# Attention and expert layer on 8 cores: the keys of a score group side by side, and the expert sort spread over earlier slots

**Profile.** How to read it: one execution, slowest core, us unless ns; L and a number is a source line. 1 busy time by engine, 2 the same in 40 slices (tenths; PEclk the granted TensorE clock), 3 DMA queues, 4 the chain that set the end, 5 groups by cost and what they waited for, 6 DMA issues and landing times.

```text
span 1496.7 us, 43432 instructions; the slowest of 8 cores (1484.5 to 1496.7 us)
## 1 busy us (share of the span) xinstructions
PE 1385.9 (93%) x15354; PEld 968.6 (65%) x15354; DVE 842.8 (56%) x1373; ACT 693.9 (46%) x1194; POOL 882.9 (59%) x575
## 2 busy tenths in 40 slices
PE   3589999999999999999999999999964789999998
PEld 2377777777777777777777777777743444554444
DVE  5256666666656666666556666666668533333333
ACT  2245665655555665665555555555511122222221
POOL 9346666565666666565665655556525446666665
PEclk9579999999999999999999999999975799999999
DMA  9945877778787878778788644444447399999997
GB/s 170 165 122 108 197 167 173 166 171 180 163 188 163 189 168 179 170 168 181 161 191 167 177 115 132 134 129 135 115 129 212 127 237 187 186 191 181 177 171 123
DMA packets 295387, 245.72 MB, mean 164 GB/s; under 512 B 223086, under 2 KB 228206, under 8 KB 295184
## 3 DMA queue, kind: packets, MB, share of 16 engines
q1 hardware_dynamic: 195824, 170.04, 40.5%
q0 software_dynamic: 96992, 72.90, 34.0%
q10 hardware_dynamic: 2368, 0.01, 0.1%
HBM read 133.01 MB, written 121.14 MB: 170 GB/s over the span
## 4 chain that ended last, share of the span: by engine, by line
PE 67%; DVE 12%; issue 7%; DMA 6%; POOL 3%; ACT 3%; DVEq 0%; another core or an unknown queue 0%; ACTq 0%; SPq 0%; POOLq 0%
PE DB L530 13%; PE SB L603 10%; PE DB L586 8%; PE DB L753 6%; PE DB L541 4%; PE SB L753 4%; PE AVB L633 4%; PE DB L565 3%; PE TB L512 3%; DVE VST L963 3%; DMA WupV<-Wup 2%; PE DB L575 2%; ACT xnT L790 2%; DMA LO<-xh,idx 2%; PE AVB L753 2%
## 5 line engine op out<-in xcount | busy, mean ns | idle before, releaser
L272 POOL TENSOR_TENSOR P<-P,R 128x512 bf16<-128x512 bf16 x128 | 134.3, 1049 | 454.3 <-DVE R L953 454.3
L530 PE MATMUL DB<-xnT,WqS 128*128 128x256 bf16 x2048 | 248.5, 276 | 11.3 <-DMA WqS<-Wq 8.4
L586 PE MATMUL DB<-WoutS,OST 128*128 128x512 bf16 x1024 | 251.3, 390 | 0.7 <-DVE X L936 0.7
L530 PEld LDWEIGHTS DB<-xnT,WqS 128*128 128x128 bf16 x2048 | 197.3, 99 | 39.2 <-issue 15.4
L603 PE MATMUL SB<-Kx,Qx 68*64 68x64 bf16 x2048 | 204.5, 369 | 0.0
L603 PEld LDWEIGHTS SB<-Kx,Qx 68*64 68x64 bf16 x2048 | 179.3, 268 | 24.9 <-issue 16.7
L927 DVE TENSOR_TENSOR Qx<-DB,bqc 128x512 bf16<-128x512 f32 x128 | 88.5, 691 | 183.0 <-PE DB L530 182.3
L586 PEld LDWEIGHTS DB<-WoutS,OST 128*128 128x128 bf16 x1024 | 99.7, 100 | 113.0 <-issue 12.3
L369 POOL DMA_INDIRECT out<-Rr,idx x71 | 113.4, 1597 | 93.2 <-DVE Rr L1137 54.6
L266 POOL TENSOR_TENSOR LO<-XN,HI 128x1024 bf16<-128x1024 f32 x64 | 148.0, 2313 | 22.4 <-ACT HI L784 22.0
L278 POOL TENSOR_TENSOR X<-X,XN 128x1024 f32<-128x1024 f32 x64 | 160.9, 2514 | 0.0
(11 more groups left out here) (149 smaller groups left out, 2201.2 us busy)
## 6 DMA issues: line engine op xcount, KB each, us to landing
X<-x SPq DMA_DIRECT2D x32, 1024.0 KB, 7.0
out<-X SPq DMA_DIRECT2D x64, 512.0 KB, 4.4
xh<-HI SPq DMA_DIRECT2D x64, 256.0 KB, 3.7
vrow<-VST SPq DMA_DIRECT2D x64, 256.0 KB, 3.5
V<-vrow SPq DMA_DIRECT2D x128, 128.0 KB, 3.4
WXS<-ew POOLq DMA_DIRECT2D x64, 256.0 KB, 5.6
WeT<-WXS SPq DMA_DIRECT2D x64, 256.0 KB, 4.3
WeS<-WeT SPq DMA_DIRECT2D x64, 256.0 KB, 5.3
```

The source lines that it names most:

```text
L272: g.tensor_tensor(p3, p3, r3, ALU.mult).then_inc(s_scl, 1)
L530: last = t.matmul(db[:, (c % 2)*TT:(c % 2)*TT+TT], WqS[:, kc*D+c*128:kc*D+(c+1)*128], xnT[i % 2][:, kc*TT:(kc+1)*TT], start=(kc == 0), sto ...
L586: last = t.matmul(db[:, :], OST[i % 2][:, c*TT+h*128:c*TT+(h+1)*128], WoutS[:, c*D+half*512:c*D+half*512+512], start=(c == 0), stop=(c == 7))
```

**Old kernel.**

- time, median of 3 (lowest to highest): 1497.86 us (1497.51 to 1499.84)
- the profiled execution: 1498.45 us
- its span, slowest core (all cores 1484.5 to 1496.7): 1496.7 us
- PE busy: 1385.9 us (93%)
- PEld (weight loads) busy: 968.6 us (65%)
- DVE busy: 842.8 us (56%)
- ACT busy: 693.9 us (46%)
- POOL busy: 882.9 us (59%)
- granted TensorE clock, mean per core: 0.955 to 0.962

**Task.**

```python
xn = _layernorm(x)
x = x + attn(xn) + ffn(xn)

def attn(x, ...):                       # 16 heads of 64
    q = x @ Wq + bq
    k, v = split((x @ Wdown + bdown) @ Wup + bup)    # per head
    # scores between the 16 heads of one token, not between tokens
    att = softmax(einsum('bthd,btgd->bthg', q, k) / 8)
    return einsum('bthg,btgd->bthd', att, v) @ Wout + bout

def ffn(x, gate_w, expert_w):           # 8 experts, 1024x1024 each
    chosen = argmax(einsum('bsh,eh->bse', x, gate_w), axis=-1)
    return x + expert_w[chosen] applied to x
```

**Patch.** Kx is laid out as (parity, group, token, head pair) in place of (parity, head pair, token, group), so that the 64 moving columns of one score matmul come in eight runs of 8 neighbouring elements (before: none are neighbours); ACT's evacuation now reads PSUM in order and writes every eighth element. Qx stays as it was.

The choice of experts is done in three parts (slices 0 to 31 after step 16, the next after step NT-2, the last two in step NT-1). Counts per slice, prefix and totals are made by matmuls in place of DVE's six steps of doubling. The eight batches of one-hots move to step NT-1, slots 4 to 7, and step NT, slots 0 and 1 (before: step NT, slots 1 to 4); DVE multiplies by the token number, ACT by the slice number, in place of POOL. W of the last two tiles moves to step NT slots 0 to 3, 6 and 7, and step NT+1 slot 2. The four memsets behind the table and the two before the blocks go; Gr[4] and Gr[5] lie in XN[0], and five gathers start at step NT, slot 5.

```diff
-ORDER = ("lat", "gate", "Q0", "Q1", "K0", "K1", "Q2", "K2", "PSP", "PST", "Q3", "K3", "V0", "V1", "W0", "W1",
+ORDER = ("lat", "gate", "Q0", "Q1", "K0", "K1", "Q2", "K2", "PST", "Q3", "PSP", "K3", "V0", "V1", "W0", "W1",
...
     def k_cols(b, grp):
-        return Kx[b][0:68, :].rearrange("p (o c t g) -> p g t o c", o=2, c=8, t=4)[:, grp]
+        return Kx[b][0:68, :].rearrange("p (o g t c) -> p g t o c", o=2, g=64, t=4)[:, grp]
...
             for c in (2*j, 2*j + 1):
-                last = a.activation(Kx[i % 2][:, c*TT:(c+1)*TT].rearrange("p (t g) -> p t g", t=4),
-                                    DB[u % 3][:, (c % 2)*TT:(c % 2)*TT+TT].rearrange("p (g t) -> p t g", t=4),
+                last = a.activation(Kx[i % 2][:, 0:2048].rearrange("p (x c) -> p c x", c=8)[:, c],
+                                    DB[u % 3][:, (c % 2)*TT:(c % 2)*TT+TT],
                                     AF.Identity, bias=bk8[:, c:c+1], scale=0.125)
...
+    def late_w(k, s):
+        if k == NT and s < 4:
+            return ((NT - 2, s),)
+        if k == NT and s >= 6:
+            return ((NT - 1, s - 6),)
+        if k == NT + 1 and s == 2:
+            return ((NT - 1, 2), (NT - 1, 3))
+        return ()
...
-        return range((slot - 1)*NBAT//4, slot*NBAT//4) if k == NT and 1 <= slot <= 4 else ()
+        return {-4: (0,), -3: (1,), -2: (2,), -1: (3,), 0: (4, 5), 1: (6, 7)}.get(slot, ())
...
-        def numbers(b):
-            g.wait_ge(s_he, b + 1)
-            he = HE[b % 2].rearrange("p (s j) -> p s j", s=8)
-            hb = HB[b % 2].rearrange("p (u s j) -> p u s j", u=2, s=8)
-            g.tensor_tensor(hb[:, 0], he, tokv[:, 0:1].unsqueeze(2).broadcast_to([128, 8, NB]), ALU.mult)
-            g.tensor_tensor(hb[:, 1], he, iotaR[:, b*8:b*8+8].unsqueeze(2).broadcast_to([128, 8, NB]),
-                            ALU.mult).then_inc(s_hot, 1)
...
+        def numbers(b):
+            a.wait_ge(s_he, b + 1)
+            for s in range(8):
+                last = a.activation(HB[b % 2][:, (8 + s)*NB:(9 + s)*NB], HE[b % 2][:, s*NB:(s+1)*NB], AF.Copy,
+                                    scale=float(8*b + s))
+            last.then_inc(s_hot, 1)
...
+        def slice_counts():
+            db = bank(U["PST"])
+            t.wait_ge(s_const, 1)
+            t.wait_ge(s_oh, 3)
+            for e in range(8):
+                last = t.matmul(db[0:NS, e:e+1], OH[:, :].rearrange("p (s e) -> p e s", e=8)[:, e], ones[:, 0:1],
+                                start=True, stop=True)
+            last.then_inc(s_dense, 1)
+
+        def ranks():
+            db = bank(U["PSP"])
+            t.matmul(db[:, 0:8*NS], Ltri[:, :], OH[:, :], start=True, stop=False)
+            t.wait_ge(s_cn, 1)
+            t.matmul(db[:, 0:8*NS], ones[0:NS, :], XN[1][0:NS, :].bitcast(BF16)[:, 0:8*NS], start=False, stop=True)
+            t.matmul(DB[U["PST"] % 3][:, 8:16], ones[0:NS, :], cnt[:, :], start=True, stop=True).then_inc(s_dense, 1)
...
-        def prefix():
-            a, b = fC, fD
-            for k in steps:
-                v.tensor_copy(es(b)[:, :, 0:k], es(a)[:, :, 0:k])
-                done(v.tensor_tensor(es(b)[:, :, k:NS], es(a)[:, :, k:NS], es(a)[:, :, 0:NS-k], ALU.add))
-                a, b = b, a
...
-            for r in range(3):
-                v.memset(Gr[r][:, :], 0.0)
-            v.memset(Gr[3][:, :], 0.0).then_inc(s_z, 1)
...
+                for b in hot_batches(8*(k - NT) + s):
+                    onehots(b)
+                if k == NT and s == 3:
+                    table()
                 if k == NT and s == 5:
-                    table()
+                    block_experts()
```

More of the change, by code:

```diff
@@ L96, in build_core @@
     iotaE = sb("iotaE", [128, 8], F32)
-    iotaK = sb("iotaK", [128, NS], F32)
     iotaR = sb("iotaR", [128, 128], F32)
@@ L113, in build_core @@
     prf = sb("prf", [128, NS], F32)
-    ebw = sb("ebw", [1, 8*NB], F32)
+    OH = sb("OH", [128, 8*NS], BF16)
+    cnt = sb("cnt", [NS, 8], BF16)
+    nbi = sb("nbi", [128, 8], I32)
     ebf = sb("ebf", [1, NB], F32)
@@ L170, in build_core @@
     GTr = [sb(f"GTr{r}", [128, D], BF16) for r in range(3)]
-    Gr = [HI[0], HI[1], LO[0], LO[1]] + [sb(f"Gr{r}", [128, D], BF16) for r in range(2)]
+    Gr = [HI[0], HI[1], LO[0], LO[1]] + [XN[0][:, r*512:(r+1)*512].bitcast(BF16) for r in range(2)]
     Rr = [sb(f"Rr{r}", [128, D], F32) for r in range(NG)]
@@ L200, in build_core @@
     s_wst = [sem(f"we_stored{r}") for r in range(4)]
-    s_so = sem("sort_step"); s_oh = sem("onehot_done"); s_hot = sem("numbers_of_slots"); s_rk = sem("rank_onehots"); s_he = sem("block_onehots"); s_tbm = sem("table_mm")
-    s_idx = sem("table_done"); s_ebi = sem("block_experts_done"); s_z = sem("gather_rows_zeroed")
+    s_so = sem("sort_step"); s_oh = sem("onehot_done"); s_hot = sem("numbers_of_slots"); s_rk = sem("rank_onehots"); s_cn = sem("slice_counts_masked"); s_he = sem("block_onehots"); s_tbm = sem("table_mm")
+    s_idx = sem("table_done"); s_ebi = sem("block_experts_done");
     s_we = [sem(f"we_loaded{e}") for e in range(8)]
@@ L226, in build_core, with hot_batches @@
     NBAT = NS//8
-    def hot_batches(k, slot):
-        return range((slot - 1)*NBAT//4, slot*NBAT//4) if k == NT and 1 <= slot <= 4 else ()
+    def late_w(k, s):
[6 more added lines that the diff above has]
+        return ()
+    def hot_batches(slot):
+        return {-4: (0,), -3: (1,), -2: (2,), -1: (3,), 0: (4, 5), 1: (6, 7)}.get(slot, ())
     @block.gpsimd
@@ L300, in pool @@
         g.affine_select(out=mkK, in_=mkK, compare_op=ALU.not_equal, fill=1.0,
-                        base=0, pattern=[[0, 8], [-1, 4], [0, 64]], channel_multiplier=1).then_inc(s_mk, 1)
+                        base=0, pattern=[[0, 64], [-1, 4], [0, 8]], channel_multiplier=1).then_inc(s_mk, 1)
         g.dma_start(WoutS[:, :].rearrange("p (k f) -> p k f", k=8),
@@ L309, in pool @@
         g.tensor_copy(iotaB[:, :], itmp[:, 0:NB])
-        g.tensor_scalar(iotaK[:, :], itmp[:, 0:NS], 128.0, None, ALU.mult)
         g.tensor_scalar(iotaE[:, :], itmp[:, 0:8], -8.0, None, ALU.add).then_inc(s_c, 1)
@@ L329, in first_gathers @@
                 g.wait_ge(s_his[h], 16*NT)
-            g.wait_ge(s_z, 1)
-            for j in range(4):
+            for j in range(NG - 1):
                 gather_hi(j)
-        def numbers(b):
-            g.wait_ge(s_he, b + 1)
-            he = HE[b % 2].rearrange("p (s j) -> p s j", s=8)
-            hb = HB[b % 2].rearrange("p (u s j) -> p u s j", u=2, s=8)
-            g.tensor_tensor(hb[:, 0], he, tokv[:, 0:1].unsqueeze(2).broadcast_to([128, 8, NB]), ALU.mult)
-            g.tensor_tensor(hb[:, 1], he, iotaR[:, b*8:b*8+8].unsqueeze(2).broadcast_to([128, 8, NB]),
-                            ALU.mult).then_inc(s_hot, 1)
         for k in range(NT + 2):
@@ L354, in pool @@
                     lo(k + 1, (s - 3)//2)
-                for b in hot_batches(k, s):
-                    numbers(b)
-                if k == NT and s == 7:
+                if k == NT and s == 5:
                     first_gathers()
-        g.wait_ge(s_z, 2)
-        gather_hi(4)
         for i in range(NT):
@@ L668, in pe @@
                     q_unit(k, 2)
[L669 to L675, removed]
                 if p and s == 3:
                     q_unit(k, 3)
+                if k == NT - 1 and s == 3:
+                    ranks()
                 if p and s == 4:
                     v_unit(k, 1)
-                if w and s == 4:
+                if w and k < NT and s == 4:
                     w_unit(k - 2, 0)
-                if w and s == 5:
+                if w and k < NT and s == 5:
                     w_unit(k - 2, 1)
@@ L685, in pe @@
                     v_unit(k, 3)
-                if w and s == 6:
+                if w and k < NT and s == 6:
                     w_unit(k - 2, 2)
-                if w and s == 7:
+                if w and k < NT and s == 7:
                     w_unit(k - 2, 3)
+                for i, j in late_w(k, s):
+                    w_unit(i, j)
                 if s % 2 == 0 and 0 <= n - 1 < NQ:
@@ L700, in pe @@
                     k_unit(k, 2)
+                if k == NT - 1 and s == 2:
+                    slice_counts()
                 if p and s == 3:
@@ L709, in pe @@
                     transposes(k + 1, s - 4)
-                for b in hot_batches(k, s - 1):
+                for b in hot_batches(8*(k - NT) + s - 1):
                     table_mm(b)
@@ L886, in act @@
                     t_evac(k + 1, s - 4)
+                for b in hot_batches(8*(k - NT) + s):
+                    numbers(b)
         TBS = [TB, PTB]
@@ L964, in v_evac @@
                             ALU.add).then_inc(s_df[u % 3], 1)
-        fA, fB = XN[0][:, 0:8*NS], XN[0][:, 512:512+8*NS]
-        fC, fD = XN[1][:, 0:8*NS], XN[1][:, 512:512+8*NS]
-        OH = HI[0][:, 0:8*NS]
+        fB = XN[0][:, 0:8*NS]
         step = [0]
@@ L974, in done, with choose @@
             v.wait_ge(s_so, step[0])
```

(86 more changed lines are left out.)

**After the run.** Change in run time: +3.6%.

The changed kernel took 1555.07 us (median of 5 runs, lowest 1551.51) against 1497.86 us before. The ratio is 1.0364, 95% interval 1.0321 to 1.0407: slower by 3.6%, where 1440 us had been forecast. The profiled execution has a span of 1549.9 us, against 1496.7 us before.

What follows compares the result with a forecast made beforehand. The prediction took the kernel to be bound by PE while the tiles are worked (busy 395.3 of 400 us). Its sum was 1498 - 40 (scores) - 18 (sort) = 1440 us, range 1390 to 1482.

Steps and rivals of the forecast that it cites:

- ACT's scattered write of Kx should cost no more: its time goes by elements.: In ACT's evacuation into Kx: the scattered write was claimed to add no cost, since time goes by elements; no number given.
- The term for the scores: Score matmuls on PE: from 100 ns to 80 ns each with Kx in runs of 8, 20 ns x 2048 = 40 us.
- Which read sets the pace: Score matmuls: about 50 to 60 ns if moving reads pace or share a path with loads; little won if loads alone.
- The term for the sort: Boundary from 1060 to 1203 us: some 30 us off the DVE and POOL chain, counted as 18 us for DVE's one-hots.
- The 293 us from 1203 us to the end stay: Expert blocks, from 1203 us to the end: claimed to stay at 293 us.
- The forecast's way to a slower end: Loads pace scores; one-hots in DVE's queue hold back the last projected tile, boundary plus 10 us: 1508 us; slower, chance 0.04.

**Why the prediction was wrong.**

**The step that failed: "ACT's scattered write of Kx should cost no more: its time goes by elements."** It was argued from the number of elements, which stays at 256; no row showed ACT writing single bf16 elements 16 bytes apart. The evacuation went from 482 to 1547 ns, eight of them a tile. With that write alone put into the kernel before, the time rose from 1498.6 to 1630.2 us, and the evacuation had 1573 ns while the score matmuls stayed at 99.6 ns. That write is the main cause of the slower time: it alone cost 132 us, while the new read alone won 30 to 32 us and the new sort alone 22 us.

How it reaches the end: ACT was busy only 46% of the span, so on average there seemed to be room, but each pair of Kx evacuations frees one of three PSUM banks for which PE's next dense product waits. In the stretch from 660 to 1060 us the waits went from 1.9 to 38.7 us, from 0.2 to 3.5 us a tile. Behind 11 of the 22 waits TensorE's granted clock was at 0.50 for some time, which in one unit took sixteen Q matmuls from 1.91 to 3.54 us; by busy time, a tile's 64 Q matmuls went from 7.6 to 8.2 us and its 32 output matmuls from 7.6 to 8.2 us. That is some 4.7 us more a tile, and against it stands the gain of (99.7 - 73.9) ns x 64 = 1.7 us. The net of some 3.0 us is near the 86 us / 31 = 2.8 us by which each tile grew on the slowest core (2.5 us by the median of the cores).

**The term for the scores (40 us won): right in sign for the read, wrong for the change.** The forecast took 80 ns a score matmul; 73.9 ns were measured. With the read alone changed the kernel took 1470.2 us, ratio 0.9785 (0.9747 to 0.9823), 30 to 32 us less. The forecast's sum also let every nanosecond of the scores reach the end; of the (99.7 - 73.8) ns x 2048 = 53 us, some 20 did not, and part of them is found in PE's waits for ACT (10.9 to 20.3 us) and for a small DMA (11.0 us on the core looked at). With the layout as a whole, read and write, and the sort left as it was, it took 1592.0 us, ratio 1.0603 (1.0562 to 1.0644). So the term was 90 to 93 us lost, and not 40 won; put beside the new sort it was 79 us (1555.1 against 1476.1 us).

**Which read sets the pace: left open by the forecast, and the answer is that both count.** The moving read in runs took a score matmul from 99.7 to 73.9 ns; with both reads among neighbours it cost 28 ns, and the kernel took 1439.0 us. So the strides had cost 72 ns of the 99.7, where the forecast had estimated 60 to 70, and 46 of the 72 went with the read of Qx, the weight load. The load of Qx, whose own read did not change, fell from 87 to 46.5/696 = 67 ns of busy time when the moving read came in runs. Whether one read slows the other is not shown by that: the loads' busy time fell about as the pace of the whole did (87 of 99.7, 67 of 73.9), and a record may hold waiting.

**The term for the sort (18 us won): right.** With the sort and the late projections alone the kernel took 1476.1 us, ratio 0.9855 (0.9826 to 0.9884), 22 us less. The chain had been choosing over all slices, POOL's numbers at about 3.6 us a batch, and the last projections; POOL's 1979 + 1594 ns a batch became eight ACT instructions of 249 ns each and 357 ns of DVE a batch, and the boundary, from the last tile's latent projection to the first expert matmul, went from 122.7 to 96.4 us. In the whole change it still gave 22.4 us there (24.6 by the median of the cores). Which of its pieces gave how much was not run.

**"The 293 us from 1203 us to the end stay": right within 2 us.** On the slowest cores the expert matmuls ran over 276.2 us in the changed kernel against 286.6 before, but the kernel before ranges from 277.5 to 286.6 us over its cores. The medians of the cores are 280.7 us before and 278.7 us in the changed kernel and with the sort alone.

**The forecast's way to a slower end was not the one taken.** It named one-hots in DVE's queue at the boundary, where time was won. The loss lay in the steady tiles, on ACT, where a sentence without a number had closed the question.

**What to carry to other kernels.**

Moving a stride from a read to a write doesn't remove it: cost both sides from a row with that very step, and if no row has one, give the rival a chance and a price of its own. An engine at half load can still pace the kernel when its result frees a buffer of a short ring; ask how late that one instruction may be, not how busy its engine is. Small idle gaps on TensorE can be paid twice, once as the gap and again as matmuls at half clock behind it; here 11 of 22 were. Before a time is split into parts, compare the same stage over all cores: here a stage on the slowest core was up to 7 us from the median of that stage.

**What the runs showed of the hardware that was not expected.**

- ScalarE, writing 256 bf16 a partition from PSUM into SBUF: 482 ns with neighbours, 597 ns at 4 bytes apart, 840 ns at 8 bytes, 1547 ns at 16 bytes. The Trainium skill (SBUF — State Buffer, Specifications (TRN2)) gives SBUF lines of 16 bytes, full bandwidth from two accesses to a line on, and a penalty for each new line. The step to a new line at every element is the dearest here, as by that rule; but 8 bytes apart is two accesses to a line and cost 358 ns more, which that rule doesn't have, and the measurement decides.
- In order or with a step of 16 bytes, ScalarE's read of float32 from PSUM made no difference: 482 ns either way with a write among neighbours.
- A 68x64 score matmul: 99.7 ns with both operands strided, 73.9 ns with the moving one in runs of 8, 28 ns with both among neighbours. The weight load's busy time fell from 87 to 67 ns though only the moving read had changed; whether the reads hinder each other or the load's record holds waiting was not told apart.
- The granted clock behind an idle time of PE did not follow from the length of that idle time: sixteen matmuls behind 2.17 us ran at 0.50, sixteen others behind 2.15 us at 1.00, and eight behind 1.07 us at 0.50. In 400 us with 22 such waits, 11 were followed by half clock, and the mean was 0.95.
